# Gated linear attention on one core: log gates and the output product as split fp32r products, and a new order at the tile's end

## The chip, the core and the metric

The kernel runs on one core of one Trainium2 chip. The core has a matrix engine (TensorE, PE in the profile, with its weight loads listed apart as PEld), a vector engine (VectorE, DVE), an engine for activation functions (ScalarE, ACT), a general engine (GpSimd, POOL) and an engine that issues transfers (SyncE, SP). The metric is the device time of one execution in microseconds (us).

## The reference, cut to what matters

x is 8 x 1024 x 512 in float32. The first layer adds to x a product of the normalized x with `W_in` and a "depooled" context: an exponentially decaying sum over context rows, whose row index is the running count of segment ends. The second layer is a gated linear attention with eight heads of 64, one dense state and four routed states (one expert per row):

```python
h = layernorm(x)                      # the kernel folds the mean into the weights
q1, k1, v = h @ Wq * scale, h @ Wk, h @ Wv
q2, k2 = h @ Wqa @ Wqb * scale, softmax(h @ Wka @ Wkb)      # low rank, per head
gk1 = log_sigmoid(h @ Wg1a @ Wg1b + bg1) / 16               # log gates, two sets
gk2 = log_sigmoid(h @ Wg2a @ Wg2b + bg2) / 16
g = h @ Wga @ Wgb
# per head, recurrence: S_t = diag(exp(gk_t)) S_{t-1} + k_t^T v_t ; o_t = q_t S_t
o = gla(q1, k1, v, gk1) + sum over experts of gla(q2 * fac, k2 * fac, v, gk2 * mask)
o = o * rsqrt(mean(o * o, per head) + eps) * norm_w * (g * sigmoid(g))
x = x + o @ Wo
```

The recurrence is evaluated in chunks of 64 rows: running sums of the log gates inside a chunk give factors exp(g) and exp(-g) on queries and keys, and the sum over the whole chunk gives the decay of the state.

## The kernel before, in words

The 8192 rows are cut into 64 tiles of 128 rows. The kernel is written by hand for each engine: every engine has its own instruction stream, one function `step(i, u)` per engine, and semaphores (`at(engine, semaphore, tile)` waits until that semaphore has counted up to the tile) set the order between them. Inside one engine the order of the text is the order of execution. A step works on three tiles at once: tile a = i (first layer), tile b = i - 1 (projections, gates, scores' inputs) and tile c = i - 2 (attention, states, output). The loop is unrolled by two.

What PE does in a step, in order: scores of the routed attention of tile c (`attention(k2_t, q2_t)`, L707); the low-rank product (`low`, L692 to L694); the turn (transposition through PE, `turn`, L680) of x; scores of the dense attention (L707); the turn of the low-rank rows (L782); queries (`wq`); gate products (L743, L745); keys (`wk`); low-rank up products (L736); attention times v (L713, L720); the first half of the queries' product with the routed states (`routed(0)`, L728); the running sums of the first log gates (L820); `routed(1)` (L728); the running sums of the second log gates (L826); values (`wv`); the context product (L843); the routed states' update (L850); the product with `W_in`; the dense state's update (L862); the decays (L867, L869); five turns, of o_n, q1, k1, q2, k2; the product with Wo in two halves (L894, L901) with the turn of the new x between them.

Products of 512 columns with `wq`, `wk`, `wv`, `w_in` and `low` are "split": an fp32 operand is held as a sum of two fp32r values, hi (rounded) and lo (the remainder), and the product is hi x hi + hi x lo + lo x hi (`times`). The products with the log gates and with Wo are plain f32 products before the change.

The other engines around the change:

- DVE makes the log gates (`gate_l`, L1147), then the row maxima and differences for k2's softmax (L1153, L1155), the context's weights (`w_depool`, L1161: decay_w times in_past), and then the sums over the four experts of `routed(0)` (L1173, L1175, from bank `pair_r`, which v's product uses next) and of `routed(1)`, and adds the dense part (L1182). Later it multiplies q1 and q2 by their gate factors (L1186, L1190), and makes o_ss, o_var, the depooled rows (L1210), the states' sums (L1215, L1219), o_n (L1225), kt2 (L1231) and the new x1 (L1243).
- ACT makes exponentials and logarithms, copies PSUM to SBUF and rounds hi parts (q2 at L569, Square of o at L586, o_t at L599).
- POOL multiplies the states by their decays (L421, L465), adds b_in to x (L429), keeps x1 for the residual (L435), multiplies o by the gate (L439), takes the power for the rms (L441), makes kt1 (L448) and e2m (L452), scales the depooled rows by g_init (L456) and adds x to them (`resid`, L459).
- Ahead of the loop the weights are loaded through SP's queue, centred on DVE, rounded on ACT (L510), and their remainders are made on DVE (L986). DVE scales Wo by norm_w (L1007).

Of the kernel before, what the change touches and what calls it, by code (L numbers as in the profile page):

```python
# [40 lines left out]
WEIGHTS = 5 + 3 * KC  # L41
# [5 lines left out]
def xattn_ffn(nc, x, ctx_in, lens, w_in, b_in, g_res, g_init, wq, wk, wv, wqa, wqb, wka, wkb,  # L47
# [14 lines left out]
    with stack:  # L62
# [3 lines left out]
        def sem(name):  # L66
# [11 lines left out]
        cum_mat = sb("cum_mat", [P, P])  # L78
# [9 lines left out]
        wo_s = sb("wo_s", [P, KC, D])  # L88
# [30 lines left out]
        xhat_lo = sb("xhat_lo", [P, KC, P], F32R)  # L119
        tri_bound = sb("tri_bound", [P, P], BF16)  # L120
        dist = sb("dist", [P, P])
# [3 lines left out]
        w_depool = decay_w  # L125
        depool = sb("depool", [P, D])
        depool_last = sb("depool_last", [P, D])
        carry_w = sb("carry_w", [P, 1])
        resid = sb("resid", [P, D])
# [5 lines left out]
        low_tok = sb("low_tok", [P, 3 * P])  # L135
        up_hi = sb("up_hi", [P, 3 * P], F32R)
# [15 lines left out]
        cum_mat2 = sb("cum_mat2", [P, P])  # L152
        z2_half = sb("z2_half", [P, 2, NE])
# [6 lines left out]
        sig = sb("sig", [P, D])  # L160
# [6 lines left out]
        e1m = sb("e1m", [P, D])  # L167
        e2p = sb("e2p", [P, D])
# [6 lines left out]
        k1_t = sb("k1_t", [P, PAIRS, P])  # L175
        q2_t = sb("q2_t", [P, PAIRS, P])
        k2_t = sb("k2_t", [P, PAIRS, P])
# [7 lines left out]
        o_n = sb("o_n", [P, D])  # L185
        o_sq = o_n
        o_t = sb("o_t", [P, KC, P])
        ctx_bin = o_n[:, :].bitcast(BF16)

        ones, mean_of, mean_of_q = mask2[:, 0, :], mask2[:, 1, :], cum_mat2[:, :]  # L190
# [14 lines left out]
        w_stage = [[sig, q2, q1, k1], [x1, e1p, e1m, e2p], [o, resid, q1_t[:, :, :].rearrange("p a t -> p (a t)"), k2_exp]]  # L205
# [22 lines left out]
            dep_made dep_copied dep_moved xb_made dep_scaled resid_made w_made x1_made x1_stats x1_mean x1_var x1_rs  # L228
# [4 lines left out]
            z_made z_neg z_exp z_ln l_made g_neg g_exp g_ln sig_made silu_made  # L233
# [6 lines left out]
            o_turned o_t_made y_made res_made  # L240
# [42 lines left out]
        def live(tile):  # L283
            return not isinstance(tile, int) or 0 <= tile < NT
# [5 lines left out]
        def _(sp):  # L290
# [7 lines left out]
            wo_by_head = wo.rearrange("(a m j d) n -> m j d a n", a=2, m=2, j=2)  # L298
            for m in range(2):
                for j in range(2):  # L300
                    sp.dma_start(wo_s[m * DK:(m + 1) * DK, 2 * j:2 * j + 2, :], wo_by_head[m, j]).then_inc(s["weights_in"], 16)
            for stage, src in zip(w_stage, (wq, wk, wv)):
                for k in range(KC):
                    sp.dma_start(stage[k][:, :], src[k * P:(k + 1) * P, :]).then_inc(s["weights_in"], 16)

# [16 lines left out]
            load_ctx(0, 0)  # L322

# [970 lines left out]
```

## Time and profile before

| | |
|---|---|
| median of 3 runs | 2478.19 us (2476.67 to 2478.49) |
| the profiled execution: its own time | 2478.13 us |
| its span (first to last instruction) | 2476.0 us |
| PE busy | 2398.0 us, 97% |
| PEld busy | 1728.3 us, 70% |
| DVE busy | 1953.2 us, 79% |
| ACT busy | 1214.5 us, 49% |
| POOL busy | 1079.2 us, 44% |
| mean granted clock of PE | 0.99 of full speed |

The profile is of one execution. Busy time of PE includes the time in which a product's last columns drain, so overlapping products are counted once. The chain that ended last is followed back from the last instruction: at each step to what released it, or to the instruction before it on its engine. In a timeline an instruction's length on PE includes its way through the array; in the chain the pieces are the steps from one end to the next.

### The profile page before, as it was taken

The page shows a single profiled execution, that of the slowest core. Times are in us where ns is not written, and L with a number is a line of the kernel's source. Part 1 is how long each engine was busy: PE and PEld are TensorE (multiplying, and loading weights), DVE is VectorE, ACT ScalarE, POOL GpSimd, SP SyncE. Part 2 cuts the span into 40 slices and gives each one's busy share as a digit, 9 for nine tenths or more (in the row PEclk, how much of TensorE's full clock was granted, in tenths as well). Part 3 has the DMA queues.
Part 4 walks back from the last instruction along what each step waited for, and adds up shares of the span by engine and source line. Part 5 has one row for each costly group of instructions (what it writes and reads, how often), then busy time and mean ns, then how long its engine had stood idle before and what let it go on. Part 6 is the DMA issues. An engine that isn't in the chain of part 4 may idle for free.

```text
span 2476.0 us, 47861 instructions
## 1 busy us (share of the span) xinstructions
PE 2398.0 (97%) x16047; PEld 1728.3 (70%) x16047; DVE 1953.2 (79%) x4332; ACT 1214.5 (49%) x2387; POOL 1079.2 (44%) x804
## 2 busy tenths in 40 slices
PE   3599999999999999999999999999999999999997
PEld 2377777777777777777777777777777777777775
DVE  6687787787787787787788788778778778778775
ACT  2254555555455455455455455455455545545542
POOL 1235435444444444444443543543544444444452
PEclk9799999999999999999999999999999999999998
DMA  4223223323323323322322322322322332332320
GB/s 130 26 38 44 26 38 42 25 38 42 30 35 42 32 33 41 42 23 40 42 24 39 42 25 39 42 25 38 42 25 38 42 28 36 42 31 34 41 17 9
DMA packets 44976, 91.09 MB, mean 37 GB/s; under 512 B 9044, under 2 KB 9140, under 8 KB 44952
## 3 DMA queue, kind: packets, MB, share of 16 engines
q1 hardware_dynamic: 39904, 89.20, 28.7%
q10 hardware_dynamic: 5048, 1.59, 0.3%
q8 instruction: 13, 0.21, 0.0%
q14 instruction: 11, 0.09, 0.0%
HBM read 57.22 MB, written 16.78 MB: 30 GB/s over the span
## 4 chain that ended last, share of the span: by engine, by line
PE 96%; DVE 3%; POOL 0%; ACT 0%; issue 0%; SPq 0%; DMA 0%; DVEq 0%; POOLq 0%
PE pair_r L692 11%; PE pair_r L694 10%; PE pair_r L693 10%; PE pair_a L707 6%; PE pair_o L713 5%; PE pair_a L850 5%; PE pair_o L894 5%; PE pair_o L901 4%; PE pair_o L720 3%; PE pair_z L820 3%; PE pair_z L826 3%; PE pair_a L728 3%; PE pair_o L867 2%; PE pair_r L728 2%; PE pair_a L680 2%; PE pair_o L869 2%
## 5 line engine op out<-in xcount | busy, mean ns | idle before, releaser
L439 POOL TENSOR_TENSOR o<-o,g_silu 128x512 f32<-128x512 f32 x64 | 101.4, 1584 | 770.7 <-ACT o_n L586 770.7
L416 POOL TENSOR_TENSOR rs_a<-var_a,minus_half 128x2 f32<-128x2 f32 x64 | 45.0, 704 | 457.4 <-DVE var_a L1075 457.4
L594 ACT ACTIVATE v_e<-pair_r,onehot_rs 128x512 f32<-128x512 f32 x256 | 155.0, 689 | 128.8 <-PE pair_a L850 128.8
L1231 DVE SCALAR_TENSOR_TENSOR kt<-e2m,fac,k_rec 128x512 f32<-128x512 f32 x64 | 109.1, 1705 | 74.4 <-POOL e2m L452 74.4
L707 PEld LDWEIGHTS pair_a<-q_t,k_t 64*128 64x128 f32 x2048 | 124.3, 187 | 53.4 <-issue 49.4
L707 PE MATMUL pair_a<-q_t,k_t 64*128 64x128 f32 x2048 | 148.7, 285 | 1.9 <-DVE pair_a L1038 1.4
L465 POOL TENSOR_TENSOR state<-state,dec 128x1280 f32<-128x1280 f32 x64 | 149.0, 2328 | 2.4 <-DVE state L1236 2.4
L421 POOL TENSOR_TENSOR state<-state,dec_first 128x1280 f32<-128x1280 f32 x64 | 149.4, 2334 | 0.3
L527 ACT CAST xhat_hi<-pair_o 128x512 fp32r<-128x512 f32 x64 | 37.4, 585 | 226.1 <-PE pair_o L680 226.1
L599 ACT COPY o_t<-pair_a 128x512 f32<-128x512 f32 x64 | 37.4, 585 | 224.2 <-PE pair_a L680 224.2
L1263 DVE TENSOR_TENSOR xn_lo<-pair_z,xn_hi 128x512 fp32r<-128x512 f32 x64 | 44.3, 692 | 125.0 <-ACT xn_hi L627 125.0
L713 PEld LDWEIGHTS pair_o<-v,att 128*128 128x128 f32 x1024 | 120.7, 194 | 25.2 <-issue 23.6
L713 PE MATMUL pair_o<-v,att 128*128 128x64 f32 x1024 | 129.6, 280 | 1.4 <-DVE att L1094 1.4
L850 PE MATMUL pair_a<-v_e,kt 128*64 128x256 f32 x1024 | 125.6, 388 | 3.3 <-DVE o L1182 3.3
L692 PE MATMUL pair_r<-wv_hi,xn_hi 128*128 128x512 f32 x256 | 126.7, 495 | 0.0
L1147 DVE SCALAR_TENSOR_TENSOR gate_l<-gate_l,pair_z 128x1024 f32<-128x1024 f32 x64 | 78.1, 1221 | 60.0 <-ACT gate_l L557 60.0
L850 PEld LDWEIGHTS pair_a<-v_e,kt 128*64 128x64 f32 x1024 | 68.1, 137 | 79.4 <-issue 47.9
L894 PE MATMUL pair_o<-wo_s,o_t 128*128 128x512 f32 x256 | 121.9, 599 | 0.7 <-ACT o_t L599 0.7
L901 PE MATMUL pair_o<-wo_s,o_t 128*128 128x512 f32 x256 | 120.4, 593 | 0.0
L452 POOL TENSOR_TENSOR e2m<-k_exp,e2m 128x512 f32<-128x512 f32 x64 | 111.7, 1745 | 0.0
L692 PE MATMUL pair_r<-wq_hi,xn_hi 128*128 128x512 f32 x256 | 111.4, 435 | 0.0
L692 PE MATMUL pair_r<-w_in_hi,xhat_hi 128*128 128x512 f32 x256 | 109.3, 427 | 0.0
(370 smaller groups left out, 7535.1 us busy)
## 6 DMA issues: line engine op xcount, KB each, us to landing
ctx<-in_ctx SPq DMA_DIRECT2D x64, 512.0 KB, 3.6
xs<-in_x SPq DMA_DIRECT2D x64, 256.0 KB, 3.7
depool_last<-depool SPq DMA_DIRECT2D x64, 256.0 KB, 11.1
out<-x_late SPq DMA_DIRECT2D x64, 256.0 KB, 2.0
ctx<-in_L_xattn_W_in SPq DMA_DIRECT2D x1, 1024.0 KB, 6.6
wo_s<-in_L_ffn_Wo SPq DMA_DIRECT2D x4, 256.0 KB, 9.2
q<-in_L_ffn_Wq SPq DMA_DIRECT2D x2, 256.0 KB, 10.6
b_in_s<-in_L_xattn_b_in ACTq DMA_DIRECT2D x1, 256.0 KB
```

The costliest lines, as they stand in the source:

```text
L421: g.tensor_tensor(state[:, :, :, :], state[:, :, :, :], dec_first[:, pc, :, :].unsqueeze(3).to_broadcast([P, PAIRS, SLOTS, DK]), ALU.mult) ...
L465: g.tensor_tensor(state[:, :, :, :], state[:, :, :, :], dec[:, pc, 1, :, :].unsqueeze(3).to_broadcast([P, PAIRS, SLOTS, DK]), ALU.mult).th ...
L594: last = sc.mul(v_e[:, e, :], bank[3][:, :], onehot_rs[:, e:e + 1])
L692: mm(dst, x_hi[:, k, :], w_hi[:, k, :], start=(k == 0), stop=False)
L693: mm(dst, x_hi[:, k, :], w_lo[:, k, :], start=False, stop=False)
L694: return mm(dst, x_lo[:, k, :], w_hi[:, k, :], start=False, stop=(k == KC - 1))
L707: last = mm(pair_a[:, j, pr * P:(pr + 1) * P], kt[rows(j), pr, :], qt[rows(j), pr, :], start=first and pr == 0, stop=not first, skip_group ...
L713: mm(pair_o[:, j, pr * DK:(pr + 1) * DK], att1[:, j, pr, :], v[:, pc, head_cols(pr, j)], start=(pr == 0), stop=False, skip_group_check=True)
L728: last = mm(pair[:, j, :].rearrange("p (e a d) -> p a e d", e=NE, a=2)[:, pr % 2], q2_t[rows(j), pr, :], state[rows(j), pr, 1:SLOTS, :], s ...
L850: last = mm(bank[bk][rows(j), which * NE * DK:(which + 1) * NE * DK], kt2[:, hd], v_e[:, :, hd], start=True, stop=True)
L894: mm(bank[2][:, :], o_t[:, k, :], wo_s[:, k, :], start=(k == 0), stop=False)
L901: last = mm(bank[2][:, :], o_t[:, k, :], wo_s[:, k, :], start=False, stop=(k == KC - 1))
```

## The change

1. The log gates are split. ACT rounds `gate_l` to `gate_hi` (two 128x512 copies), POOL makes `gate_lo` (two 128x512 subtractions). The running sums become two fp32r products each, and move behind both halves of `routed`. The decays become fp32r products with the hi and lo parts, and move ahead of the dense state's update.
2. The product with Wo becomes three fp32r products for each of four row groups (hi x hi, hi x lo, lo x hi), all after the turn of x1 and the scores, next to the low-rank product of the following tile. ACT makes `o_t_hi`, DVE makes `o_t_lo`. Wo's split is made ahead of the loop: POOL scales it, ACT rounds it, POOL makes the remainder. DVE and SP wait for POOL's clearing of the state and of depool_last (`zeroed`) before the loop.
3. The order of the turns changes to q2, k2, q1, k1, o_n, x1. The scores of the routed attention are made at the end of the step for tile b instead of at the start of the next step for tile c. Their masking on DVE moves to the same place. On DVE the sums for k2's softmax and kt2 move forward.
4. On POOL the gating of o and its power move behind kt1 and e2m, and g_init is multiplied onto the context (in place) instead of onto the depooled rows.
5. Several tiles share one place in SBUF: o_n, the Square of o and q1; k1 and k1_t; k2_exp and k2_t; q2 and sig; resid and e1m; the hi and lo parts of o_t and of xhat. New waits go with them. The turn of o_n writes bank 7 (that of the W_in product) instead of bank 6, and the low-rank product writes bank 1 instead of bank 2.

The core of the diff:

```diff
@@ POOL, before the loop
-            g.memset(state[:, :, :, :], 0.0)
-            g.memset(depool_last[:, :], 0.0)
...
+            for k in range(KC):
+                pool.wait_ge(s["wo_in"], 16 * 2 * KC)
+                g.tensor_scalar(wo_rows[k], wo_rows[k], norm_col[:, 0:1], 0.0, ALU.mult, ALU.add).then_inc(s["wo_scaled"], 1)
+            for k in range(KC):
+                pool.wait_ge(s["wo_rounded"], k + 1)
+                g.tensor_tensor(wo_lo[:, k, :], wo_rows[k], wo_hi[:, k, :].bitcast(F32), ALU.subtract).then_inc(s["wo_split"], 1)
+            pool.wait_ge(s["wo_split"], KC)
+            g.memset(state[:, :, :, :], 0.0)
+            g.memset(depool_last[:, :], 0.0).then_inc(s["zeroed"], 1)
@@ POOL, step (the gating of o and its power move from here to behind e2m)
+                if live(a):
+                    at(pool, s["ctx_sq"], a)
+                    g.tensor_tensor(ctx[:, pa, 0:D], ctx[:, pa, 0:D], g_init_s[:, :], ALU.mult).then_inc(s["ctx_scaled"], 1)
+                if live(b):
+                    for z, hi, lo in ((0, "l_hi1_made", "l_lo1_made"), (1, "l_hi2_made", "l_lo2_made")):
+                        at(pool, s[hi], b)
+                        at(pool, s["dec_made"], b - 1)
+                        g.tensor_tensor(gate_lo[:, z, :], gate_l[:, z, :], gate_hi[:, z, :].bitcast(F32),
+                                        ALU.subtract).then_inc(s[lo], 1)
...
-                    g.tensor_tensor(resid[:, :], depool[:, :], g_init_s[:, :], ALU.mult).then_inc(s["dep_scaled"], 1)
...
-                    g.tensor_tensor(resid[:, :], resid[:, :], xs[:, pa, :], ALU.add).then_inc(s["resid_made"], 1)
+                    g.tensor_tensor(resid[:, :], depool[:, :], xs[:, pa, :], ALU.add).then_inc(s["resid_made"], 1)
@@ ACT, step
                     sc.mul(q2[:, :], bank[6][:, :], fac_q[:, 0:1]).then_inc(s["q2_copied"], 1)
+                    at(act, s["l_made"], b)
+                    at(act, s["dec_made"], b - 1)
+                    sc.copy(gate_hi[:, 0, :], gate_l[:, 0, :]).then_inc(s["l_hi1_made"], 1)
+                    sc.copy(gate_hi[:, 1, :], gate_l[:, 1, :]).then_inc(s["l_hi2_made"], 1)
...
                     at(act, s["o_turned"], c - 1)
+                    at(act, s["qt1_made"], b)
                     sc.activation(o_sq[:, :], o[:, :], ACT.Square).then_inc(s["o_sq_made"], 1)
...
+                    sc.copy(o_t_hi[:, :, :], bank[7][:, :].rearrange("p (c t) -> p c t", c=KC)).then_inc(s["o_hi_made"], 1)
@@ PE, step: the gates
                     routed(0, pair_r).then_inc(s["o_half_made"], 1)
-                if live(b):
-
-                    at(pe, s["l_made"], b)
-                    mm(bank[0][:, :], cum_mat[:, :], gate_l[:, 0, :], start=True, stop=True).then_inc(s["gt1_made"], 1)
-                if live(c):
                     at(pe, s["q2_copied"], c + 1)
                     at(pe, s["k2_subbed"], c + 1)
                     routed(1, pair_a).then_inc(s["o_made"], 1)
                 if live(b):
-                    mm(bank[1][:, :], cum_mat2[:, :], gate_l[:, 1, :], start=True, stop=True).then_inc(s["gt2_made"], 1)
+                    at(pe, s["l_hi1_made"], b)
+                    mm(bank[0][:, :], cum_mat1[:, :], gate_hi[:, 0, :], start=True, stop=False)
+                    at(pe, s["l_hi2_made"], b)
+                    mm(bank[1][:, :], cum_mat2[:, :], gate_hi[:, 1, :], start=True, stop=False)
+                    at(pe, s["l_lo1_made"], b)
+                    mm(bank[0][:, :], cum_mat1[:, :], gate_lo[:, 0, :], start=False, stop=True).then_inc(s["gt1_made"], 1)
+                    at(pe, s["l_lo2_made"], b)
+                    mm(bank[1][:, :], cum_mat2[:, :], gate_lo[:, 1, :], start=False, stop=True).then_inc(s["gt2_made"], 1)
@@ PE, step: the decays (now ahead of the dense state's update), the turns, the scores and Wo
+                    for k in range(KC):
+                        for gate, first in ((gate_hi, True), (gate_lo, False)):
+                            mm(bank[2][:, 2 * k:2 * k + 2], gate[:, 0, k * P:(k + 1) * P], half_r[:, :],
+                               start=first, stop=not first)
+                        for gate, first in ((gate_hi, True), (gate_lo, False)):
+                            last = mm(bank[2][:, 8 + 8 * k:16 + 8 * k], gate[:, 1, k * P:(k + 1) * P],
+                                      z2_half[:, :, :].rearrange("p j e -> p (j e)"), start=first, stop=not first)
...
+                    at(pe, s["o_n_made"], c)
+                    at(pe, s["x1_made"], c + 2)
+                    turn(7, o_n).then_inc(s["o_turned"], 1)
...
+                    attention(k2_t, q2_t, True).then_inc(s["a2_made"], 1)
...
+                    at(pe, s["o_hi_made"], c)
+                    at(pe, s["dec_exped"], c + 1)
+                    pe.wait_ge(s["wo_split"], KC)
+                    for k in range(KC):
+                        mm(bank[2][:, :], o_t_hi[:, k, :], wo_hi[:, k, :], start=(k == 0), stop=False)
+                        mm(bank[2][:, :], o_t_hi[:, k, :], wo_lo[:, k, :], start=False, stop=False)
+                    at(pe, s["o_t_made"], c)
+                    for k in range(KC):
+                        last = mm(bank[2][:, :], o_t_lo[:, k, :], wo_hi[:, k, :], start=False, stop=(k == KC - 1))
@@ DVE
-            then(ve.tensor_scalar(wo_s[:, :, :], wo_s[:, :, :], norm_col[:, 0:1], None, ALU.mult))
...
+                    ve.tensor_tensor(o_t_lo[:, :, :], bank[7][:, :].rearrange("p (c t) -> p c t", c=KC),
+                                     o_t_hi[:, :, :].bitcast(F32), ALU.subtract).then_inc(s["o_t_made"], 1)
```

## Rows read from the trace of the kernel before

**Rows 1.** The page, parts 1 (busy us, share, instructions) and 4 (the chain, by engine).

```profile
PE 2398.0 (97%) x16047; PEld 1728.3 (70%) x16047; DVE 1953.2 (79%) x4332; ACT 1214.5 (49%) x2387; POOL 1079.2 (44%) x804
...
PE 96%; DVE 3%; POOL 0%; ACT 0%; issue 0%; SPq 0%; DMA 0%; DVEq 0%; POOLq 0%
```

**Rows 2.** The window of one tile: us, busy (x instructions) of each engine, clock, DMA.

```profile
1202.30:1239.12 36.82, 36.82 (x250) 26.60 (x249) 29.63 (x67) 18.82 (x37) 16.74 (x13) 1.00 0.29 36
```

**Rows 3.** The chain in order of time, gate stage: start us, us, what.

```profile
1209.23 0.92 PE pair_r L728 x8
1210.14 1.05 PE pair_z L820 x2
...
1212.27 1.05 PE pair_z L826 x2
1213.32 0.23 PE pair_r L692
```

**Rows 4.** The chain in order of time, the tile's end.

```profile
1222.43 0.31 PE pair_o L867 x2
1222.74 0.23 PE pair_o L869 x2
...
1226.55 1.72 PE pair_o L894 x4
...
1228.70 1.72 PE pair_o L901 x4
...
1231.52 0.32 PE pair_o L692
1231.84 0.12 PE pair_o L693
```

**Rows 5.** Weight loads by form (L869 f32, L694 fp32r): busy us, mean ns.

```profile
L869 PEld LDWEIGHTS pair_o<-z_half,gate_l 128*128 128x128 f32 x512 | 77.7, 192 | 0.0
...
L694 PEld LDWEIGHTS pair_o<-low_hi,xn_lo 128*128 128x128 f32 x256 | 48.0, 188 | 0.0
```

**Rows 6.** Timeline of DVE in the gate stage: start us, us, instruction, idle before.

```profile
1207.37 1.22 DVE L1147 SCALAR_TENSOR_TENSOR gate_l<-gate_l,pair_z 128x1024 f32<-128x1024 f32 x1 [0.93 <-ACT gate_l L557]
...
1209.84 0.28 DVE L1161 TENSOR_TENSOR decay_w<-decay_w,in_past 128x128 f32<-128x128 f32 x1
1210.27 0.48 DVE L1173 TENSOR_SCALAR o<-pair_r,onehot_late 128x256 f32<-128x256 f32 x1
1210.79 1.52 DVE L1175 SCALAR_TENSOR_TENSOR o<-pair_r,onehot_late,o 128x256 f32<-128x256 f32 x3
```

**Rows 7.** Timeline of ACT: a rounding ahead of the loop, and the gate stage.

```profile
45.82 0.62 ACT L510 CAST wq_hi<-sig 128x512 fp32r<-128x512 f32 x1 [18.32 <-DVE sig L971]
...
1208.02 0.68 ACT L569 ACTIVATE q<-pair_a,fac_q 128x512 f32<-128x512 f32 x1
```

**Rows 8.** Timeline of POOL and DVE at the tile's end.

```profile
1219.21 1.30 POOL L448 TENSOR_TENSOR kt<-k,e1m 128x512 f32<-128x512 f32 x1
...
1220.17 0.89 DVE L1225 TENSOR_TENSOR o_n<-o,o_rs 128x512 f32<-128x512 f32 x1
1220.46 1.75 POOL L452 TENSOR_TENSOR e2m<-k_exp,e2m 128x512 f32<-128x512 f32 x1
...
1222.17 1.26 POOL L456 TENSOR_TENSOR resid<-depool,g_init_s 128x512 f32<-128x512 f32 x1
1222.24 1.74 DVE L1231 SCALAR_TENSOR_TENSOR kt<-e2m,fac,k_rec 128x512 f32<-128x512 f32 x1 [1.18 <-POOL e2m L452]
...
1225.20 0.75 DVE L1243 SCALAR_TENSOR_TENSOR x<-pair_r,rs_a,resid 128x512 f32<-128x512 f32 x1 [0.89 <-issue]
```

**Rows 9.** Timeline of PE: the second product of v, with its full length.

```profile
1213.39 0.39 PE L693 MATMUL pair_r<-wv_lo,xn_hi 128*128 128x512 f32 x1
```

**Rows 10.** Timeline of DVE ahead of the loop.

```profile
57.50 0.68 DVE L986 TENSOR_TENSOR wq_lo<-k,wq_hi 128x512 fp32r<-128x512 f32 x1
...
69.43 1.28 DVE L1007 TENSOR_SCALAR wo_s<-wo_s,norm_col 128x2048 f32<-128x2048 f32 x1
```

More of the change, by code:

```diff
@@ L40 @@
 B_COEF = math.exp(LOGP)
-WEIGHTS = 5 + 3 * KC
+WEIGHTS = 1 + 3 * KC
 SELECTED = 10
@@ L119, in xattn_ffn @@
         xhat_lo = sb("xhat_lo", [P, KC, P], F32R)
+        o_t_hi, o_t_lo = xhat_hi, xhat_lo
         tri_bound = sb("tri_bound", [P, P], BF16)
-        dist = sb("dist", [P, P])
         decay_w = sb("decay_w", [P, P])
@@ L125, in xattn_ffn @@
         w_depool = decay_w
+        cum_mat = decay_w
         depool = sb("depool", [P, D])
@@ L204, in xattn_ffn @@
         hi_no = scratch[1][:, 3, 0:NCOL]
-        w_stage = [[sig, q2, q1, k1], [x1, e1p, e1m, e2p], [o, resid, q1_t[:, :, :].rearrange("p a t -> p (a t)"), k2_exp]]
+        w_stage = [[depool, q2, q1, k1], [x1, e1p, e1m, e2p], [o, e2m, q1_t[:, :, :].rearrange("p a t -> p (a t)"), k2_exp]]
+        wo_rows = [xs[:, 1, :], depool_last[:, :], *(state[:, :, :, :].rearrange("p a s d -> p (a s d)")[:, j * D:(j + 1) * D] for j in range(2))]
         w_low = kt1[:, :, :].rearrange("p a n -> p (a n)").rearrange("p (c n) -> p c n", c=KC)
@@ L681, in turn @@
                 return last
-            def product(bk, lhs_t, w):
-                for k in range(KC):
-                    last = mm(bank[bk][:, :], lhs_t[:, k, :], w[:, k, :], start=(k == 0), stop=(k == KC - 1))
-                return last
             def times(dst, x_hi, x_lo, w_hi, w_lo, k):
@@ L865, in step @@
                 if live(b):
-                    for k in range(KC):
-                        mm(bank[2][:, 2 * k:2 * k + 2], gate_l[:, 0, k * P:(k + 1) * P], half_z[:, :],
-                           start=True, stop=True)
-                        last = mm(bank[2][:, 8 + 8 * k:16 + 8 * k], gate_l[:, 1, k * P:(k + 1) * P],
-                                  z2_half[:, :, :].rearrange("p j e -> p (j e)"), start=True, stop=True)
-                    last.then_inc(s["dec_made"], 1)
-                if live(c):
-                    at(pe, s["o_n_made"], c)
-                    at(pe, s["kv0_added"], c)
-                    turn(6, o_n).then_inc(s["o_turned"], 1)
-                if live(b):
+                    at(pe, s["qt2_made"], b)
+                    at(pe, s["kv1_added"], b - 1)
+                    turn(5, e2p).then_inc(s["q2_turned"], 1)
+                    at(pe, s["kt2_made"], b)
+                    at(pe, s["gt1_exped"], b)
+                    turn(0, kt2).then_inc(s["k2_turned"], 1)
                     at(pe, s["qt1_made"], b)
@@ L898, in step @@
                     turn(1, x1).then_inc(s["xn_turned"], 1)
[L899 to L901 removed]
+                if live(b):
+                    at(pe, s["q2_t_made"], b)
+                    at(pe, s["k2_t_made"], b)
+                    at(pe, s["kv0_added"], b - 1)
+                    attention(k2_t, q2_t, True).then_inc(s["a2_made"], 1)
+                if live(c):
+                    at(pe, s["o_hi_made"], c)
[5 more added lines that the diff above has]
+                    at(pe, s["o_t_made"], c)
+                    for k in range(KC):
+                        last = mm(bank[2][:, :], o_t_lo[:, k, :], wo_hi[:, k, :], start=False, stop=(k == KC - 1))
                     last.then_inc(s["y_made"], 1)
```

162 lines of the change are left out of this document (83 added, 79 removed).

## The prediction, made before the changed kernel was run

> **What bounds the kernel now.** I read the page first. TensorE (PE) is busy 97% of the span and the chain that ended last runs through it for 96% [rows 1]; what changes the time must change PE's stream or make PE wait. One tile of the steady state, read as a window, takes 36.82 us, and PE is busy for all of it at a granted clock of 1.00 (the 2.4 GHz level); the other engines have room in sum: VectorE (DVE) 29.63, ScalarE (ACT) 18.82, GpSimd (POOL) 16.74 us [rows 2]. So no engine takes PE's place by its sum. The room has to be where the change wants it, and for that I follow one tile through the chain in order of time [rows 3, 4] and then the other engines' timelines at the same microseconds [rows 6 to 8]. All times of day below are of this one tile; 64 tiles run alike.
>
> **Three prices on PE.** A 128x512 fp32r product whose predecessor used the array in the same shape costs 0.233 us (the 0.23 of L692 at 1213.32 [rows 3]). An f32 product of that size is two instructions: four products with Wo take 2 x 1.72 = 3.44 us, 0.86 each [rows 4]. A product that follows instructions of another array shape pays about 0.20 more: the first low-rank product, behind the 64-row scores, takes 0.32 and the next 0.12 [rows 4]; L820 and L826, each behind 64-row state products, take 1.05 instead of 0.86 [rows 3].
>
> **PE's stream, edit by edit.**
> *Gates.* From the start of the first half of the routed state product (1209.23) to the end of L826 (1213.32) PE spends 4.09 us: half, L820, half, L826 [rows 3]. After: two halves in a row (2 x 0.92) and four fp32r products (0.43 for the first with its switch, then 3 x 0.233 = 0.70), 2.97. Saving 1.12.
> *Wo.* Twelve fp32r products at 0.233 are 2.80 against 3.44: saving 0.64. The switch of 0.20 that the low-rank product pays now [rows 4] is paid by the first Wo product instead, since the scores of the new tile move in front of Wo. Nothing else is won by that move.
> *Decays.* Eight f32 products with 2 or 8 moving columns become sixteen fp32r ones. Before, each is two instructions, so 16 at 0.115 (0.23 for two of L869 [rows 4]); after, also 16. They are paced by the weights, 128x128 each, and an fp32r weight load lasts 188 ns where the f32 one lasts 192 [rows 5]. Saving 0, at 0.115 each; the low-rank fp32r products have the same 0.12.
> The turns only change places. In sum 1.76 us a tile, 113 us over 64: 2365 us, if PE never waits.
>
> One rule of the Trainium skill speaks to the decays ("TensorE: Matmul & The Clock Gate", section on weight-path perf modes): the fast weight load is switched on when the type is not FP32, and about 2x was measured. If fp32r counted, the sixteen loads would halve and the sum would fall by another 59 us; the two load rows being alike, I go by them.
>
> **What PE will wait for.** The gates now pass through ACT and POOL before PE has all of them.
> The log gates are ready on DVE at 1207.37 + 1.22 = 1208.59 (L1147 [rows 6]). ACT is then just done with q2 (1208.02 + 0.68 = 1208.70) and rounds the first half; such a rounding from SBUF took 0.62 [rows 7], so about 1209.32. POOL is idle there before the change; with about 0.06 for the hand-over it begins the first remainder at 1209.38. A POOL subtraction of this size has no row in fp32r; its neighbours are 1.26 and 1.30 where nothing disturbs them and 1.75 where something does [rows 8]. I take 1.27: first remainder at 1210.65, second at about 1212.1. PE, two halves and two gate products later, wants them from 1211.7 on, so by this alone it would lose about 0.2.
>
> The dearer thing is what POOL disturbs. In [rows 8] o_n on DVE (both inputs in SBUF, L1225) is issued at 1220.17 while POOL's L448 runs until 1220.51, and ends at 1221.06; the product for kt2 (L1231) is issued 0.07 us behind POOL's L456, which ends at 1223.43, and ends at 1223.98, after 1.74 us. Both end 0.55 us after POOL does. Conversely L452, issued at 1220.46, lasts 1.75 because it stands behind o_n. So a POOL operation and a DVE operation with two SBUF inputs don't overlap; the later one waits out the earlier. Between two POOL operations DVE gets its turn (o_n between L448 and L452).
> In the new gate stage DVE reaches such an operation at 1209.84: w_depool, L1161, decay_w times in_past [rows 6]. It now meets the first remainder, waits until 1210.65 and ends at about 1210.85 instead of 1210.12. Behind it in DVE's queue stand the sums over the experts: the first four (L1173, L1175) took from 1210.27 to 1212.31, 2.04 us [rows 6]; they become 1210.88 to 1212.92. They read PSUM, and PE may not begin v (same bank) before they are done. So v begins at 1212.97, and its first product, into an empty array, ends 0.39 later (a full length, L693 [rows 9]), at 1213.36; before it ended at 1213.55. **Of the 1.12 us of the gates 0.2 is left.** The second remainder at 1212.1 hides behind this.
> Bounds: if w_depool isn't held up, the four sums end at 1212.31 as now, v's first product at 1212.75: 0.80 left. If it must wait for both remainders (1211.9), v's first product ends near 1214.6: 1.05 lost.
>
> **The tile's end.** Wo waits for o_t_hi (ACT) and o_t_lo (DVE, 0.7 us, PSUM input); four turns, the scores and eight products with the high part lie between the turn of o_n and the first use of the low part, more than 3 us. Hidden; without that cover 1.4 us. The turn of o_n now writes the bank of the W_in product and so waits for x1. Before, x1 ends at 1225.95 after two waits of DVE: 1.18 for POOL's e2m and 0.89 for POOL's residual [rows 8]. Both shrink: POOL does kt1 and e2m ahead of the gating, and the residual is one operation where it was two (the product with g_init now acts on the context, early in the tile, where POOL is idle). Against that DVE comes 0.6 late out of the sums, waits about 0.75 for the Square on ACT, which must now let qt1 finish because it writes over q1, and kt2 can still meet POOL's power. That puts x1 between 1225.1 and 1226.0; PE wants it behind the decays (16 x 0.115 from 1222.43) and four turns, near 1225.9, less the 0.2 won. I charge 0.05, with 0 to 0.25 as bounds. Behind that wait stand x1's own turn, the scores and Wo, thus the whole next tile.
> ACT's two roundings (1.2 us a tile) and the Square stand ahead of v_e and the copies for the turns; ACT waits for PE there with room, 0. SP's queue keeps its order; it waits once, for the cleared state.
>
> **Outside the loop.** Wo's eight transfers carry the same bytes behind the other weights. DVE loses the scaling of Wo (1.28, L1007 [rows 10]), but POOL's four remainders fall into DVE's row of two-input subtractions (L986), which lies on the chain: 4 x 1.27 = 5.1 if each pushes in, 0 if none. The four scalings on POOL can do the same earlier; 0 to 5, taken as 1.5. Together +5. In the first tile no state product covers the way over ACT and POOL: +1.5.
>
> **The sum.** Per tile 0.20 + 0.64 - 0.05 = 0.79; 64 x 0.79 = 50.6. The profiled execution took 2478.13 us (span 2476.0 and 2.1 around it), 0.06 from the median of the runs. 2478.1 - 50.6 + 6.5 = **2434 us**. A measurement of this kernel can't tell changes under about 0.2% from none.
>
> **Rivals.**
> *PE gets nearly all* (0.24). w_depool slips through, or POOL's hold is shorter than its row. Then 0.80 + 0.64 = 1.44 a tile: 2478 - 92 + 6 = 2392; with no wait at all 2371. For it: PSUM-fed operations are not held (the state sums next to L448); against it the 0.55 us of [rows 8], twice.
> *The remainders run as a pair* (0.14, the other side). They don't depend on each other, so POOL may start the second before DVE gets its turn, or both last 1.75. v's first product ends at 1214.6; a tile gains 0.64 and loses 1.05: +26, +6.5, 2510. It decides from the point at which w_depool ends after about 1211.6, for then the gates eat what Wo gives. Against it: o_n did get in between L448 and L452.
> *The tile's end stalls* (0.14). kt2 is held by the power (some 1.3 us) and the residual comes after o_n; x1 is 0.4 to 0.6 late: gain 0.3 a tile, 2460.
> *Fast loads for fp32r* (0.02): 16 x 0.115 halves, 0.92 a tile more, 2375.
> The likeliest, 0.46, has a range of its own of 2415 to 2450.
>
> **How the numbers follow.** The range leaves out the pair (0.14) and the tip of the first rival: 2380 to 2475. Faster: 0.46 + 0.24 + 0.02 and nearly all of the stalling end, 0.83; slower 0.14; same 0.03.
>
> **What would show it.** Tile period 36.0 us. w_depool lasting about 1.0 instead of 0.28, ending just behind the first remainder; v's first product waiting for the sums on DVE, not for the remainders; Wo twelve times 0.233; decays at 0.115; next low-rank product 0.12 from its first. Wrong if w_depool lasts 0.28 (then the first rival), if PE's wait ahead of v is named as POOL's remainder, or if the turn of o_n waits for x1 in every tile.

## The result and the profile after

The changed kernel takes 2417.92 us (median of 4 runs, 2414.96 to 2419.74), the one before 2477.43 us beside it (2475.56 to 2478.49). The ratio is 0.9759, 95% interval 0.9743 to 0.9776: 2.4% faster. I had forecast 2434, with 2415 to 2450 as the likeliest case's own range. The profiled execution, the fastest of the four, took 2414.96 us; its span is 2413.2.

The page after, parts 1 and 4, against [rows 1]:

```profile
PE 2309.7 (96%) x16303; PEld 1799.7 (75%) x16303; DVE 1994.5 (83%) x4397; ACT 1276.8 (53%) x2519; POOL 1215.8 (50%) x940
...
PE 53%; DVE 25%; ACT 10%; issue 10%; DVEq 1%; POOL 0%; SPq 0%; DMA 0%; ACTq 0%; POOLq 0%
```

PE issues 256 more instructions and is busy 88 us less. It is still the fullest engine, but the chain that ended last, 96% PE before, now leaves PE once per tile and comes back through DVE, ACT and DVE. The list of waits says where. Columns: who waited for whom, us in total, times, longest:

```profile
PE pair_r L725 <- DVE o L1214: 20.0, 63, 0.3
```

L725 is the first product of v and L1214 the sums over the experts: 0.32 us in each tile, the wait that the prediction named.

How long is a tile? One DVE instruction that runs once in each (the negated output gate) gives it; its row, before and after (duration min/median/max in ns, first and last start):

```profile
L1110 DVE TENSOR_SCALAR sig<-pair_o x64: 677/681/692, 106.9 to 2417.1; 128x512 f32<-128x512 f32 x64
```

```profile
L1148 DVE TENSOR_SCALAR q<-pair_o x64: 679/681/692, 107.3 to 2360.1; 128x512 f32<-128x512 f32 x64
```

The second start is 134.89 before and 139.66 after. So 62 steady tiles take 36.81 us each before and (2360.1 - 139.66) / 62 = 35.81 after: 1.00 us less, 61.8 in all (spans and starts to two decimals). The rest of the 62.8 us by which the span fell: the time ahead of the first start +0.4, the first step +4.3 (27.99 to 32.33), the tail behind the last start -5.8 (58.9 to 53.1). The medians lie only 59.5 apart; set against the 61.8 of the tiles, they leave a loss of some 2 us outside the steady tiles, where these two executions show a gain of 1.0.

The gate stage of one tile, timeline (start us, us, instruction, idle before), against [rows 3, 6]:

```profile
1219.25 1.22 DVE L1185 SCALAR_TENSOR_TENSOR gate_l<-gate_l,pair_z 128x1024 f32<-128x1024 f32 x1 [0.45 <-ACT gate_l L587]
...
1220.50 0.62 ACT L604 CAST gate_hi<-gate_l 128x512 fp32r<-128x512 f32 x1
1221.03 0.61 ACT L605 CAST gate_hi<-gate_l 128x512 fp32r<-128x512 f32 x1
...
1221.20 2.56 POOL L458 TENSOR_TENSOR gate_lo<-gate_l,gate_hi 128x512 fp32r<-128x512 f32 x2 [3.96 <-ACT gate_hi L604]
1221.71 0.91 DVE L1200 TENSOR_TENSOR decay_w<-decay_w,in_past 128x128 f32<-128x128 f32 x1
...
1222.55 0.47 DVE L1212 TENSOR_SCALAR o<-pair_r,onehot_late 128x256 f32<-128x256 f32 x1
1223.06 1.52 DVE L1214 SCALAR_TENSOR_TENSOR o<-pair_r,onehot_late,o 128x256 f32<-128x256 f32 x3
...
1224.63 0.50 PE L725 MATMUL pair_r<-wv_hi,xn_hi 128*128 128x512 f32 x1 [0.32 <-DVE o L1214]
```

w_depool (L1200) lasts 0.91 us where it took 0.28 [rows 6]. POOL's two remainders run from 1221.20 to 1223.76, the first to 1222.48; w_depool ends at 1222.62, just behind that, the sums follow, and PE begins v when they are done.

The tile's end, timeline of PE (x4: four instructions in one row; the product with Wo is L937, L938, L941), against [rows 4]:

```profile
1237.43 0.60 PE L719 MATMUL pair_r<-ident,q 128*128 128x128 f32 x4
1237.87 0.60 PE L719 MATMUL pair_z<-ident,x 128*128 128x128 f32 x4
1238.40 1.16 PE L740 MATMUL pair_a<-q_t,k_exp 64*128 64x128 f32 x16
1239.49 0.50 PE L937 MATMUL pair_o<-wo_hi,xhat_hi 128*128 128x512 f32 x1
...
1241.43 1.08 PE L941 MATMUL pair_o<-wo_hi,xhat_lo 128*128 128x512 f32 x4
1242.35 0.28 PE L725 MATMUL pair_z<-low_hi,xn_hi 128*128 128x260 f32 x1
```

Read the starts: Wo begins at 1239.49 and the low-rank product at 1242.35, 2.86 us for twelve products, and no instruction carries an idle time. The turn of o_n (1237.43) waits for nothing.

### The profile page after: what moved, and what is told of

It is laid out like the page before. It is cut to its first block, busy times and chain, and to the rows that moved or that the text cites. A ratio compares the mean times of both kernels' runs of the same rounds, so it can differ in the third digit from the quotient of the medians.

```text
span 2413.2 us, 49186 instructions
## 1 busy us (share of the span) xinstructions
PE 2309.7 (96%) x16303; PEld 1799.7 (75%) x16303; DVE 1994.5 (83%) x4397; ACT 1276.8 (53%) x2519; POOL 1215.8 (50%) x940
## 4 chain that ended last, share of the span: by engine, by line
PE 53%; DVE 25%; ACT 10%; issue 10%; DVEq 1%; POOL 0%; SPq 0%; DMA 0%; ACTq 0%; POOLq 0%
PE pair_r L725 6%; PE pair_r L727 5%; PE pair_r L726 5%; PE pair_a L881 5%; DVE o L1214 4%; DVE att L1132 3%; PE pair_o L937 3%; PE pair_a L740 3%; ACT gate_l L587 3%; PE pair_o L938 2%; ACT gate_l L585 2%; PE pair_o L941 2%; PE pair_o L895 2%; PE pair_o L874 2%; PE pair_r L719 2%
## 5 line engine op out<-in xcount | busy, mean ns | idle before, releaser
L458 POOL TENSOR_TENSOR gate_lo<-gate_l,gate_hi 128x512 fp32r<-128x512 f32 x128 | 163.9, 1302 | 261.3 <-ACT gate_hi L604 261.3
L484 POOL TENSOR_TENSOR rs<-var,minus_half 128x1 f32<-128x1 f32 x64 | 37.3, 583 | 248.3 <-DVE var L1292 248.3
L474 POOL TENSOR_TENSOR o<-o,g_silu 128x512 f32<-128x512 f32 x64 | 81.5, 1273 | 125.4 <-ACT q L624 125.4
L624 ACT ACTIVATE q<-o 128x512 f32<-128x512 f32 x64 | 40.4, 631 | 184.8 <-DVE e1p L1230 169.4
L476 POOL TENSOR_TENSOR o_rs<-o_var,minus_half 128x8 f32<-128x8 f32 x64 | 128.8, 2012 | 6.8
L466 POOL TENSOR_TENSOR kt<-k,e1m 128x512 f32<-128x512 f32 x64 | 83.7, 1307 | 90.1 <-ACT e1m L614 90.1
L725 PE MATMUL pair_r<-wv_hi,xn_hi 128*128 128x512 f32 x256 | 108.7, 425 | 20.0 <-DVE o L1214 20.0
L725 PE MATMUL pair_r<-wq_hi,xn_hi 128*128 128x512 f32 x256 | 111.4, 435 | 0.0
L576 ACT ACTIVATE q<-pair_r,rs 128x512 f32<-128x512 f32 x64 | 44.1, 688 | 126.5 <-PE pair_r L727 126.5
L725 PE MATMUL pair_r<-w_in_hi,xhat_hi 128*128 128x512 f32 x256 | 108.9, 425 | 0.0
L937 PE MATMUL pair_o<-wo_hi,xhat_hi 128*128 128x512 f32 x256 | 108.2, 423 | 0.7 <-ACT xhat_hi L658 0.7
L725 PE MATMUL pair_r<-wk_hi,xn_hi 128*128 128x512 f32 x256 | 107.5, 420 | 0.0
L1313 DVE TENSOR_TENSOR x_late<-pair_o,x_late 128x512 f32<-128x512 f32 x64 | 44.3, 692 | 71.1 <-PE pair_o L941 71.1
```

The costliest lines, as they stand in the source:

```text
L458: g.tensor_tensor(gate_lo[:, z, :], gate_l[:, z, :], gate_hi[:, z, :].bitcast(F32), ALU.subtract).then_inc(s[lo], 1)
L476: g.tensor_tensor(o_rs[:, :], o_var[:, :], minus_half[:, :], ALU.pow).then_inc(s["o_rs_made"], 1)
L725: mm(dst, x_hi[:, k, :], w_hi[:, k, :], start=(k == 0), stop=False)
L937: mm(bank[2][:, :], o_t_hi[:, k, :], wo_hi[:, k, :], start=(k == 0), stop=False)
```

## The experiments

All are edits of the changed kernel unless a text says otherwise. Tile: from the second to the last start of the same DVE instruction, over 62, in the profiled execution.

| run | edit | median us | ratio to before (95%) | tile us |
|---|---|---|---|---|
| before | | 2477.43 | 1 | 36.81 |
| after | the whole change | 2417.92 | 0.9759 (0.9743 to 0.9776) | 35.81 |
| 1 | w_depool between the sums | 2397.83 | 0.9681 (0.9668 to 0.9695) | 35.53 |
| 2 | w_depool ahead of k2's maximum | 2395.93 | 0.9672 (0.9659 to 0.9685) | 35.44 |
| 3 | both remainders in one operation | 2423.34 | 0.9782 (0.9767 to 0.9797) | 35.92 |
| 4 | as 3, w_depool inside that operation | 2482.71 | 1.0024 (1.0015 to 1.0034) | 36.90 |
| 5 | gates and decays undone | 2433.20 | 0.9825 (0.9812 to 0.9839) | 36.13 |
| 6 | decays undone | 2418.44 | 0.9763 (0.9750 to 0.9776) | 35.82 |
| 7 | Wo undone | 2459.86 | 0.9934 (0.9920 to 0.9947) | 36.49 |
| 8 | gates, decays and Wo undone | 2476.89 | 0.9997 (0.9988 to 1.0006) | 36.81 |
| 9 | scores behind Wo | 2461.99 | 0.9938 (0.9925 to 0.9952) | 36.50 |
| 10 | as 2, and Wo's remainders later | 2389.76 | 0.9647 (0.9634 to 0.9660) | 35.44 |

### Runs 1 and 2: w_depool out of the way of the first remainder

```diff
@@ DVE, run 1 (removed from behind k2_subbed)
                 for half, pair, made in ((0, pair_r, s["o_half_made"]), (1, pair_a, s["o_made"])):
+                    if live(a) and half == 1:
...
+                        ve.tensor_tensor(w_depool[:, :], decay_w[:, :], in_past[:, :], ALU.mult).then_inc(s["dep_w_made"], 1)
                     if live(c):
@@ DVE, run 2: the same lines directly behind l_made, ahead of k2_max
```

> w_depool on VectorE moves behind the first four sums over the experts, nothing else changes. Theory (VectorE's w_depool is held by POOL's first remainder and delays the sums, and PE waits for them ahead of v): w_depool falls from 0.91 to about 0.3 us, the sums begin about 0.55 us earlier, the idle 0.32 us of PE ahead of v goes, and 62 tiles give about 20 us: near 2398 us. Rival A (the wait only changes its name, to the second remainder of POOL, which ends at 1223.77 and whose product PE begins at 1223.81): 2413 to 2418. Rival B (w_depool later makes the second four sums and what follows late, the turn of o_n waits for x1): above 2418.

> w_depool on VectorE moves directly behind the log gates, ahead of k2's maximum, so that it is over before POOL begins the first remainder. Theory: w_depool lasts about 0.28 us, the maximum and the subtraction of k2 come about 0.2 us later, the second half of the routed product waits for that for at most 0.1 us, v begins 0.2 to 0.3 us earlier: 2400 to 2406 us. Rival A (POOL's second remainder takes the place of the wait): 2413 to 2418. Rival B (the later k2 costs as much as the hold): 2418 or more.

Run 1 took 2397.83 us, 20.1 less than the changed kernel, to the microsecond what the theory gave; by the tiles alone it is 62 x 0.286 = 17.7. Its timeline in the same stage:

```profile
1214.29 2.51 POOL L458 TENSOR_TENSOR gate_lo<-gate_l,gate_hi 128x512 fp32r<-128x512 f32 x2 [3.95 <-ACT gate_hi L604]
1215.21 0.48 DVE L1211 TENSOR_SCALAR o<-pair_r,onehot_late 128x256 f32<-128x256 f32 x1 [0.33 <-PE pair_r L761]
1215.73 1.52 DVE L1213 SCALAR_TENSOR_TENSOR o<-pair_r,onehot_late,o 128x256 f32<-128x256 f32 x3
...
1217.17 0.28 DVE L1201 TENSOR_TENSOR decay_w<-decay_w,in_past 128x128 f32<-128x128 f32 x1
...
1217.31 0.50 PE L725 MATMUL pair_r<-wv_hi,xn_hi 128*128 128x512 f32 x1
```

DVE's first sum begins 0.92 us behind POOL's first remainder, not 1.35, and now waits for PE's routed product; PE's v carries no idle time. The sums themselves, whose large input is in PSUM, take 0.48 and 0.51 each while POOL works. Run 2 is 1.9 us faster still, below the range I gave (2400 to 2406); the medians of the two lie closer than their spread (2396.69 to 2398.93, 2391.6 to 2397.07). Rival A of both, the second remainder in the place of the wait, fell.

### Runs 3 and 4: what the pair of remainders would have cost

```diff
@@ POOL, runs 3 and 4
-                    for z, hi, lo in ((0, "l_hi1_made", "l_lo1_made"), (1, "l_hi2_made", "l_lo2_made")):
-                        at(pool, s[hi], b)
...
+                    at(pool, s["l_hi2_made"], b)
+                    at(pool, s["dec_made"], b - 1)
+                    g.tensor_tensor(gate_lo[:, :, :], gate_l[:, :, :], gate_hi[:, :, :].bitcast(F32),
+                                    ALU.subtract).then_inc(s["l_lo2_made"], 1)
@@ PE, both
-                    at(pe, s["l_lo1_made"], b)
+                    at(pe, s["l_lo2_made"], b)
@@ DVE, run 4 (w_depool removed from ahead of the sums)
                             last.then_inc(s["o_sum"], 1)
+                            if half == 0 and e == 0 and live(a):
...
+                                ve.tensor_tensor(w_depool[:, :], decay_w[:, :], in_past[:, :], ALU.mult).then_inc(s["dep_w_made"], 1)
```

> POOL forms both remainders of the log gates in one operation, which starts when both rounded halves are there; both products with a remainder wait for it. Theory (while POOL works, VectorE's w_depool with two SBUF inputs stands still): POOL runs from about 1221.65 to 1224.2, w_depool ends at about 1224.3 instead of 1222.62, v begins 1.7 us later: 62 x 1.7 = 105 us more, near 2523 us. This is the price of the recorded rival in which the remainders run as a pair. Rival A (w_depool is slowed by something else and slips through): only the first remainder's product is late, by 0.4 to 0.6 us, 2443 to 2455. Rival B (one operation is as good as two): 2418 or less.

Measured: 2423.34 us, 100 less than my theory gave. The timeline tells why:

```profile
1225.64 0.28 DVE L1199 TENSOR_TENSOR decay_w<-decay_w,in_past 128x128 f32<-128x128 f32 x1
1225.65 2.50 POOL L457 TENSOR_TENSOR gate_lo<-gate_l,gate_hi 128x1024 fp32r<-128x1024 f32 x1 [4.47 <-ACT gate_hi L604]
...
1228.20 0.50 PE L853 MATMUL pair_z<-gate_lo,cum_mat 128*128 128x512 f32 x1 [0.53 <-POOL gate_lo L457]
```

POOL waits for the second rounded half and so begins 0.01 us behind w_depool, which lasts 0.28. Nothing in the edit sets that order: POOL follows ACT's rounding, w_depool the subtraction for k2 in DVE's queue, and in 63 of the 64 tiles w_depool is ahead by less than 0.01 us. Nothing was held, and what remains is PE's 0.53 us of waiting for the long remainder. The hold was not tested here, so run 4 puts w_depool where DVE must come to it in the middle of POOL's operation.

> As the run with both remainders in one POOL operation (2423.3 us, in which w_depool was issued 0.01 us ahead of that operation and lasted 0.28 us), but w_depool stands behind the first of the four sums, so that VectorE comes to it about 0.9 us after POOL has begun. Theory (the later of a POOL operation and a VectorE operation with two SBUF inputs waits out the earlier): w_depool lasts about 1.8 us, to just behind POOL's end, the other three sums follow it, v begins 1.1 to 1.2 us later, 68 to 73 us more: 2491 to 2497 us. Rival (what was held in the changed kernel was held by something else, say by the start of an operation on POOL and not by its whole length): w_depool lasts 0.3 to 0.9 us, at most 0.3 us a tile: 2423 to 2442.

Measured: 2482.71 us, 59.4 more than run 3; the tile 0.98 longer. One tile's timeline, the row of w_depool over 62 tiles, and the longest wait of PE in the steady tiles:

```profile
1219.82 2.36 POOL L457 TENSOR_TENSOR gate_lo<-gate_l,gate_hi 128x1024 fp32r<-128x1024 f32 x1 [4.47 <-ACT gate_hi L604]
1220.72 1.61 DVE L1219 TENSOR_TENSOR decay_w<-decay_w,in_past 128x128 f32<-128x128 f32 x1
```

```profile
L1219 DVE TENSOR_TENSOR decay_w<-decay_w,in_past x62: 1381/1696/1752, 150.1 to 2401.8; 128x128 f32<-128x128 f32 x62
```

```profile
PE pair_r L724 <- DVE o L1212: 52.5, 62, 0.9
```

The same 128x128 product takes 0.28 us ahead of POOL's operation, 0.91 when it is issued 0.51 us into one of 1.28 (the changed kernel) and 1.70 when it is issued 0.8 to 0.9 us into one of 2.36 (run 4). In both it ends 0.15 behind POOL's end: the length of the hold is the rest of POOL's operation. The time is 8 us under the lower end I gave, because PE's wait for the remainder (35.2 us in all in run 3, 26.8 here) shrinks as v's wait grows. It also gives about the price of my recorded rival, in which w_depool stands ahead of four sums and not behind the first: had both remainders held w_depool, the change would have been some 0.2% slower than before.

### Runs 5 to 8: the parts alone

```diff
@@ PE, run 5 (runs 5 and 8; ACT's two roundings and POOL's remainders go too)
                 if live(b):
-                    at(pe, s["l_hi1_made"], b)
-                    mm(bank[0][:, :], cum_mat1[:, :], gate_hi[:, 0, :], start=True, stop=False)
...
+                    at(pe, s["l_made"], b)
+                    mm(bank[0][:, :], cum_mat1[:, :].bitcast(F32), gate_l[:, 0, :], start=True, stop=True).then_inc(s["gt1_made"], 1)
...
+                    mm(bank[1][:, :], cum_mat2[:, :].bitcast(F32), gate_l[:, 1, :], start=True, stop=True).then_inc(s["gt2_made"], 1)
@@ PE, decays (runs 5, 6 and 8)
+                        mm(bank[2][:, 2 * k:2 * k + 2], gate_l[:, 0, k * P:(k + 1) * P], half_r[:, :].bitcast(F32),
+                           start=True, stop=True)
@@ PE, Wo (runs 7 and 8)
-                        mm(bank[2][:, :], o_t_hi[:, k, :], wo_hi[:, k, :], start=(k == 0), stop=False)
...
+                        last = mm(bank[2][:, :], o_t_hi[:, k, :].bitcast(F32), wo_hi[:, k, :].bitcast(F32),
+                                  start=(k == 0), stop=(k == KC - 1))
```

> The log gates are not split: two f32 products as before the change, in their old places between the halves of the routed product, and the decays in f32; Wo, the order of the tile's end and the rest stay as changed. Theory (the gate edit is worth only about 0.3 us a tile, since most of its 1.12 is given back, the decays are worth 0.1 to 0.2, and the first step gains back some 4 us): 62 x 0.45 = 28, less 4: about 2442 us. Rival A (the gates give nothing): 2414 to 2420. Rival B (PE's count of 1.12 holds and the change's other parts lose): about 2485.

Measured: 2433.20 us, 15.3 more than the changed kernel; the tile is 0.32 longer. The first step is 27.96 us again, as before the change, where the split makes it 32.33. So 62 x 0.32 = 20 is what the gates earn in the loop, and 4.3 of it goes in the first step, where no state product covers the way over ACT and POOL. My 2442 counted 0.1 to 0.2 a tile for the decays, which run 6 takes away.

> The eight products for the decays are f32 again, in the place and with the tables of the changed kernel; the gate sums stay split. Theory (the 0.2 us a tile by which the decays became cheaper come from the place, behind the product with W_in, whose instructions have the same array shape, and not from the number format: 16 instructions either way, weight loads 188 and 192 ns): 2416 to 2422 us. Rival A (the format gives it): 0.2 x 63 = 12 us more, 2430. Rival B (fp32r costs more here than f32): below 2414.

Measured: 2418.44 us, no difference, and the tile 35.82. The format of the decays gives nothing: sixteen instructions either way. The 0.2 us in this expectation was my misreading: I had set the lengths of the chain's pieces beside each other, which begin where the piece before ends. From start to start the sixteen take 1.81 us before and 1.77 after.

> The product with Wo is four f32 products again, in the changed place behind the scores, with the rounded Wo and the rounded o_t read as f32 (so the remainders of both are left out of the result; they are still computed). Theory (Wo's edit is PE's own count, 3.44 against 2.80 us): 64 x 0.64 to 0.69 = 41 to 44 us more, 2459 to 2462. Rival A (the gain of Wo comes in part from the new place, not from the number format): 2440 to 2450. Rival B (PE waits elsewhere in the tile and Wo's gain is absorbed): 2420 to 2435.

Measured: 2459.86 us, 41.9 more, the tile 0.68 longer. Wo's gain is PE's own count.

> Gates and decays in f32 in their old places and Wo as four f32 products: what is left of the change is the new order of turns, scores and sums, the context's scaling, and the work ahead of the loop (the remainders of Wo are formed but not used). Theory (parts add up, the order by itself gives nothing): 2417.9 + 15.3 + 41.9 = 2475, a tile of 36.8 us. Rival A (the order itself is a gain, since x1's wait and the two waits of VectorE at the tile's end are gone): 2455 to 2465. Rival B (the order by itself costs): 2485 or more.

Measured: 2476.89 us, tile 36.81, as before the change; my sum of the parts gave 2475. The new order of turns, scores and sums, POOL's new order and the scaled context are worth nothing by themselves. 0.32 + 0.68 = 1.00 is the whole gain of a tile.

### Run 9: what the new order is for

```diff
@@ PE, the tile's end
-                if live(b):
...
-                    attention(k2_t, q2_t, True).then_inc(s["a2_made"], 1)
                 if live(c):
                     at(pe, s["o_hi_made"], c)
...
                     last.then_inc(s["y_made"], 1)
+                if live(b):
...
+                    attention(k2_t, q2_t, True).then_inc(s["a2_made"], 1)
```

> PE computes the scores behind the product with Wo instead of ahead of it; nothing else changes. The array-shape switch moves back to the first low-rank product, which costs nothing in sum. Theory (the scores cover the way of o over ScalarE's rounding): PE has only x1's turn, 0.44 us, behind o's turn and then waits 0.2 to 0.4 us for o's rounded part; the remainder of o, another 0.7 us, is hidden behind eight products: 62 x 0.2 to 0.4, 2430 to 2443 us. Rival A (nothing needs that cover): 2415 to 2421. Rival B (the remainder too comes late): 1 us or more a tile, from 2480.

Measured: 2461.99 us, 44.1 more, between my theory and rival B; the tile is 0.69 longer, while PE's wait for the rounded o is only 0.25 of it. Its timeline (PE and DVE) beside that of the changed kernel's end above:

```profile
1224.33 0.60 PE L719 MATMUL pair_z<-ident,x 128*128 128x128 f32 x4
...
1225.17 0.51 PE L932 MATMUL pair_o<-wo_hi,xhat_hi 128*128 128x512 f32 x1 [0.24 <-ACT xhat_hi L658]
...
1228.14 1.16 PE L740 MATMUL pair_a<-q_t,k_exp 64*128 64x128 f32 x16
1229.23 0.39 PE L725 MATMUL pair_z<-low_hi,xn_hi 128*128 128x260 f32 x1
1229.35 1.23 DVE L1309 TENSOR_TENSOR pair_a<-pair_a,mask 128x1024 f32<-128x1024 f32 x1 [2.53 <-PE pair_a L740]
...
1230.77 0.60 PE L719 MATMUL pair_o<-ident,xs 128*128 128x128 f32 x4
...
1231.09 0.24 DVE L1075 TENSOR_SCALAR tri_bound<-triu_b,bound 128x128 bf16<-128x128 bf16 x1
...
1231.39 0.23 PE L800 MATMUL pair_r<-tri_bound,ones_b 128*128 128x128 bf16 x1
```

From x1's turn (1224.33) to the turn of xs (1230.77) are 6.44 us where the changed kernel has 5.92 (1237.87 to 1243.79): 0.31 because Wo starts 0.84 behind x1's turn and not 0.53 behind it as the scores do, 0.11 because Wo's twelve products take 2.97 and not 2.86, the first now behind the wait, and 0.10 because the low-rank products, which again follow the 64-row scores, take 1.54 and not 1.44. Then 0.19 more: L800 starts 0.62 behind the turn of xs (0.43 in the changed kernel), since tri_bound stands behind the late masking of the scores in DVE's queue. The sum is 0.71, against 0.69 by the tile. The order gains nothing by itself (run 8), but with the scores behind Wo the changed kernel loses as much (0.69 a tile) as the split of Wo gains (0.68).

### Run 10: a version that beats both

```diff
@@ POOL, ahead of the loop (and w_depool as in run 2)
                 pool.wait_ge(s["wo_rounded"], k + 1)
+                pool.wait_ge(s["g_scaled"], 1)
                 g.tensor_tensor(wo_lo[:, k, :], wo_rows[k], wo_hi[:, k, :].bitcast(F32), ALU.subtract).then_inc(s["wo_split"], 1)
```

> Two edits: w_depool directly behind the log gates (as in the run that moved it there), and ahead of the loop POOL forms the remainders of Wo only once VectorE has scaled W_in, so that they fall where VectorE waits for PE. Theory (ahead of the loop POOL's remainders hold four of VectorE's subtractions for 1.07 us each on the path): 4.3 us less than with the first edit alone, 2391 to 2392. Rival A (that row is not what the first tile waits for): 2396. Rival B (the remainders now hold VectorE's later row, or the cleared state comes late for the loads): 2398 or more.

In the changed kernel POOL's remainders of Wo meet DVE's row of subtractions (by form; the row of [rows 10] had 0.68 for each):

```profile
L1028 DVE TENSOR_TENSOR wk_lo<-e1m,wk_hi x1: 1745/1745/1745, 58.9 to 58.9; 128x512 fp32r<-128x512 f32 x1
...
L1028 DVE TENSOR_TENSOR wv_lo<-o,wv_hi x1: 678/678/678, 62.3 to 62.3; 128x512 fp32r<-128x512 f32 x1
```

Four of them take 1.75, the others 0.68: 4 x 1.07 = 4.3. In run 10 POOL's four fall where DVE waits 6.2 us for PE:

```profile
69.98 1.26 POOL L418 TENSOR_TENSOR wo_lo<-xs,wo_hi 128x512 fp32r<-128x512 f32 x1 [31.77 <-DVE e2p L1051]
71.20 1.27 POOL L418 TENSOR_TENSOR wo_lo<-depool_last,wo_hi 128x512 fp32r<-128x512 f32 x1
72.43 2.48 POOL L418 TENSOR_TENSOR wo_lo<-state,wo_hi 128x512 fp32r<-128x512 f32 x2
```

All end at 74.9, ahead of DVE's next subtraction at 76.04. Measured: 2389.76 us, 6.2 less than run 2 (4.3 expected); in the profiled executions the first tile's marker starts at 103.95 instead of 107.89, 3.9 earlier. What goes beyond that is less than the spread of the runs (2391.6 to 2397.07 and 2388.17 to 2391.98). Against the changed kernel it is 28 us, 1.2%, for one moved instruction and one added wait.

## Why the prediction was right, and where it missed

**PE's prices.** Wo: predicted 0.64 a tile, 0.68 by run 7. Decays: predicted 0, measured 0 (run 6). The rival with fast weight loads fell: with fp32r or f32 the decays take the same time. The rule of the Trainium skill that I weighed ("TensorE: Matmul & The Clock Gate", section on weight-path perf modes) would have halved these loads if fp32r counted as a type other than FP32. No run shows that for fp32r: in the changed kernel the loads of the decays last 191 to 192 ns, in run 6, as f32, also 191 to 192, while bf16 loads of 128x128 (L800) last 99.

**w_depool held by POOL's first remainder, the sums late, v late.** Right in place and order. Predicted about 1.0 us, 0.91 measured; predicted to end just behind the first remainder, it does; PE's wait is named as the sums, not as the remainder; runs 1 and 2 remove the hold and with it the wait. *The size was off:* 0.2 of the gates' 1.12 was to be left, 0.32 is (run 5). I had the sums begin 0.23 us behind POOL's first remainder (w_depool's end 0.20 behind, the sums 0.03 behind that). They begin 0.07 behind it, at 1222.55 with the remainder ending at 1222.48, even before w_depool's row ends: 0.16 sooner. POOL also began 0.06 sooner after the log gates than I had it (0.73 us, not 0.79); against that v's first product took 0.50 and not 0.39. Together that is the 0.12.

**Why a VectorE operation waits at all.** Runs 3 and 4 show it in numbers: ahead of POOL by 0.01 us, 0.28; inside POOL's operation, 1.70. The hold works the other way too: POOL's operation takes 2.50 us in run 3, where it comes 0.01 behind w_depool, and 2.36 in run 4, where w_depool comes later. The Trainium skill ("SBUF — State Buffer", section "SBUF: two separate sides") calls the port pair that the two engines share an exclusive lock: a GpSimd operation and a VectorE one with two SBUF inputs don't share it, whichever starts first has it for its whole instruction. The traces agree.

**The bounds and rivals.** "PE gets nearly all" (2392) is about what run 2 reaches (2396) once w_depool is moved: the price of that rival was near (1.44 a tile, 1.37 by run 2), its condition did not hold. "The remainders run as a pair" (2510) did not occur; DVE does get its turn between two POOL operations (POOL's second remainder then takes 1.33 us, against 1.28 in run 2, where nothing of DVE comes between). Run 4 puts such a hold at about 2483. "The tile's end stalls" did not occur: no wait for x1, 0.05 charged and 0 measured; x1 is ready at 1236.83, 0.60 us ahead of the turn of o_n. The way of o over ACT and DVE is hidden, as I had it; I had written that it would cost 1.4 without its cover, and with the scores alone taken out of that cover (run 9) PE waits 0.25 for it and the tile is 0.69 longer.

**Outside the loop: this step failed.** Predicted +6.5 us (+5 and +1.5), measured -1.0 in the profiled executions and some +2 by the medians.

*Ahead of the loop* +0.4 in this execution, not +5; ten profiled executions with the same code there have their first marker at 107.3 to 110.2, so 0.4 to 3.3 over the 106.90 of before. The 5.1 for POOL's remainders was about right (4.3 seen), and the scaling of Wo left DVE as I said. What I missed is that DVE comes to this row of subtractions 2.5 us earlier (53.18 instead of 55.70). Of that, 1.65 is there from its first operation on (11.45 instead of 13.10): POOL's clearing of the state and of depool_last (1.17 and 0.53 us) no longer stands ahead of the constants behind which SP starts the transfers that DVE waits for (5.78 instead of 7.41). The other 0.9 was not traced.

*The first step* cost 4.3, not 1.5: PE waits 2.7 us for gate_hi alone there.

*The tail* behind the last tile's marker is 5.8 shorter; I had no term for it. Part of it goes with the clock. In the tail PE waits for other engines (busy 46.4 of 58.9 us before, 41.8 of 53.1 after), and its granted clock is no longer at 1.00 (2.4 GHz) throughout: the mean is 0.83 before and 0.86 after. Runs 2 and 6, whose code differs there from the changed kernel's only in w_depool's place or the decays' format, have 0.81 and tails of 56.0 and 56.1 us; run 1 has 0.87 and 53.3. So about 3 of the 5.8 us can be the execution and not the change; the rest stays open.

**The sum.** 62 x 1.00 + 1.0 = 62.8 instead of 50.6 - 6.5 = 44.1. Of the 19 us by which the forecast lies above the profiled execution (16 above the median), 7.5 are outside the loop, 11 in the tile (gates 0.12, Wo 0.04, the tile's end 0.05, times 62, less two tiles that I counted too many). The misses in the tile all lie on one side and bring 2417.92 near the lower end of the 2415 to 2450; outside the loop the first step, 2.8 too cheap in the forecast, and the tail that I had not counted hid each other in part, which is luck.

## What to carry to other kernels

When work moves to GpSimd, list every VectorE operation with two SBUF inputs that will be issued while it runs, and ask who stands behind it in VectorE's queue: moving one 0.28 us operation across the sums was worth 20 us here, a third of what the whole change had won. A move of instructions that gains nothing by itself can still be what lets another edit keep its gain, so try each part without the other and both without either. Price the first and the last step of a loop apart from its steady state, and look in both for what a moved preparation sets free.

## What the hardware showed that I had not expected

A hold depends on who is first by 0.01 us. In run 3, w_depool is issued at 1225.64 and POOL's operation at 1225.65: w_depool runs at full speed (0.28 us), and POOL pays only 0.14 (2.50 against the 2.36 of run 4). The other way round, to go by run 4, w_depool would have waited out nearly all of POOL's operation. And only POOL operations that read seem to hold: in the changed kernel's timeline ahead of the loop a clearing on POOL and a VectorE subtraction with two SBUF inputs overlap, and the subtraction keeps its 0.68:

```profile
61.86 1.17 POOL L419 MEMSET state<- 128x1280 f32 x1
62.27 0.68 DVE L1028 TENSOR_TENSOR wv_lo<-o,wv_hi 128x512 fp32r<-128x512 f32 x1
```

Here too the section of the Trainium skill named above says as much: a VectorE operation with two SBUF inputs contends only with a GpSimd operation that reads SBUF.
